# Relational graph layer: when the last table rows are zeroed, how the edges are cut into sets, and what TensorE does before its first table tile

## The diff under test

It has five parts. The zeroing of the last table tiles covers five tiles in place of six, and all of it is issued once both halves of W are back (before, three tiles were zeroed earlier). TensorE runs 18 in place of 12 matmuls on zeros at the start, and 18 more after its transposes, before the first table tile; that tile takes the products with `W_high` first and those with `W_low` last. The four sets have 48, 106, 126 and 111 columns in place of 60, 100, 124 and 107, with the stretches in which the later sets' one-hots are interleaved with the sums set anew. The second set's batches use three buffers in place of two (the third lies in memory that is free at that time). The prefix matmuls of the second set follow tiles 10 and 13 in place of 11 and 15. The load of the last 53 rows of x is split in two and moved from ScalarE's queue to SyncE's.

```diff
-NEW = (60, 100, 124, 107)
+NEW = (48, 106, 126, 111)
-PARTIAL = 6
+PARTIAL = 5
 EARLY = NB - PARTIAL
-BEGIN = (None, None, 30, sum(NEW[:2]) + 8)
-SPAN = (None, None, sum(NEW[:2]) - CARRY - RR - 2 - 30, NEW[2] - CARRY - RR - 12)
+BEGIN = (None, None, 30, SET_AT[2] + 20)
+SPAN = (None, None, SET_AT[2] - RR - 2 - BEGIN[2], SET_AT[3] - RR - 4 - BEGIN[3])
...
+        def buffer(i, b):
+            if i == 0:
+                return b % 2, b - 2 if b >= 2 else None
+            if b == 2:
+                return 2, None
+            number = BATCHES[0] + b - 3
+            if b < 2:
+                number = max(m for m in range(BATCHES[0]) if m % 2 == b)
+            return b % 3, number
...
+            sp.wait_ge(zero_ready, 1)
+            for lo, hi in ((0, 48), (48, NLAST)):
+                sp.dma_start(x_sb[lo:hi, NFULL, :], x[NFULL * P + lo:NFULL * P + hi, :]).then_inc(x_loaded[1], 16)
...
             pool.wait_ge(gath_zero, 1)
-            pool.wait_ge(bases_loaded, 16)
-            pool.wait_ge(x_loaded[1], 32)
+            pool.wait_ge(w_ready[0], 16)
+            pool.wait_ge(w_ready[1], 16)
             for q in range(EARLY, NB):
-                if q == EARLY + PARTIAL // 2:
-                    pool.wait_ge(w_ready[0], 16)
-                    pool.wait_ge(w_ready[1], 16)
                 pool.dma_start(rows[q * P:(q + 1) * P, :], gath[:, 0:TYPES, :].rearrange("p t o -> p (t o)")).then_inc(filled, 16)
...
-            act.wait_ge(zero_ready, 1)
-            act.dma_start(x_sb[0:NLAST, NFULL, :], x[NFULL * P:NODES, :]).then_inc(x_loaded[1], 16)
...
-                buf = made[0] % 2
-                if made[0] >= 2:
-                    dve.wait_ge(batch_used, made[0] - 1)
+                buf, earlier = buffer(i, b)
+                if earlier is not None:
+                    dve.wait_ge(batch_used, earlier + 1)
...
-            keep_warm(12, 7)
+            keep_warm(18, 7)
...
                 for c in range(YC):
                     if q == 0:
-                        pe.wait_ge(w_low, c + 1)
-                        if c == 0:
-                            pe.wait_ge(xT_copied, YC)
+                        pe.wait_ge(w_high, c + 1)
                     else:
                         pe.wait_ge(y_copied, YC * (q - 1) + c + 1)
                     bank = slice(c * BANK, (c + 1) * BANK)
                     nc.tensor.matmul(ps[:, c, :], xT[:, 0, q, :], W_high[:, bank], start=True, stop=False)
-                    nc.tensor.matmul(ps[:, c, :], xT[:, 0, q, :], W_low[:, bank], start=False, stop=False)
-                    nc.tensor.matmul(ps[:, c, :], xT[:, 1, q, :], W_high[:, bank], start=False, stop=True).then_inc(y_made, 1)
+                    nc.tensor.matmul(ps[:, c, :], xT[:, 1, q, :], W_high[:, bank], start=False, stop=False)
+                    if q:
+                        nc.tensor.matmul(ps[:, c, :], xT[:, 0, q, :], W_low[:, bank], start=False, stop=True).then_inc(y_made, 1)
+                if q == 0:
+                    for c in range(YC):
+                        pe.wait_ge(w_low, c + 1)
+                        bank = slice(c * BANK, (c + 1) * BANK)
+                        nc.tensor.matmul(ps[:, c, :], xT[:, 0, q, :], W_low[:, bank], start=False, stop=True).then_inc(y_made, 1)
...
-            pe.wait_ge(x_loaded[1], 32)
+            pe.wait_ge(x_loaded[1], 48)
             for g in range(1, XG):
                 transposes(g)
+            pe.wait_ge(xT_copied, 1)
+            keep_warm(18, 0)
             for q in range(NB):
                 table_tile(q)
...
-                if q == 11:
+                if q == 10:
                     block_prefix(1)
-                if q == 15:
+                if q == 13:
                     left_prefix(1)
```

More of the change, by code:

```diff
@@ L197, in rgcn @@
                             for d in range(2)]
+        spare = rank_all[:, :].bitcast(F16)
+        tile_buf = [in_tile[:, 0], in_tile[:, 1],
+                    inblk_all[:, 0:PB * TILES[1]].rearrange("p (q t u) -> p q t u", q=PB // 2, u=2)]
+        slot_buf = [[slots[:, b] for slots in (slot_hi, slot_lo)] for b in range(2)]
+        slot_buf.append([spare[:, d * PB * P:(d + 1) * PB * P].rearrange("p (q s u) -> p q s u", q=PB // 2, u=2) for d in range(2)])
+        def buffer(i, b):
[7 more added lines that the diff above has]
+            return b % 3, number
         code_f = sb("code_f", [P, 2, MOST], F32)
@@ L641, in batch @@
                 n, t = (hi - lo) // 2, TILES[i]
-                buf = made[0] % 2
-                if made[0] >= 2:
-                    dve.wait_ge(batch_used, made[0] - 1)
-                nc.vector.tensor_tensor(in_tile[:, buf, 0:n, 0:t, :], pairs(tile_h, lo, hi, t),
+                buf, earlier = buffer(i, b)
+                if earlier is not None:
+                    dve.wait_ge(batch_used, earlier + 1)
+                nc.vector.tensor_tensor(tile_buf[buf][:, 0:n, 0:t, :], pairs(tile_h, lo, hi, t),
                                         iota_tile[:, 0:t, :].unsqueeze(1).broadcast_to([P, n, t, 2]), ALU.is_equal)
@@ L650, in batch @@
                                              iota_slot[:, :, :].unsqueeze(1).broadcast_to([P, n, P, 2]), ALU.is_equal))
-                nc.vector.tensor_tensor(slot_hi[:, buf, 0:n, :, :], in_slot[:, 0:n, :, :],
+                nc.vector.tensor_tensor(slot_buf[buf][0][:, 0:n, :, :], in_slot[:, 0:n, :, :],
                                         pairs(code_hi[:, f:f + hi].bitcast(F16), lo, hi, P), ALU.mult)
-                nc.vector.tensor_tensor(slot_lo[:, buf, 0:n, :, :], in_slot[:, 0:n, :, :],
+                nc.vector.tensor_tensor(slot_buf[buf][1][:, 0:n, :, :], in_slot[:, 0:n, :, :],
                                         pairs(code_lo[:, f:f + hi].bitcast(F16), lo, hi, P), ALU.mult).then_inc(batch_ready, 1)
@@ L732, in _ @@
                     low_part(b + 2)
+            for g in range(BATCHES[0] + 2, XG):
+                low_part(g)
             dve.wait_ge(src_loaded[1], SRC_ALL)
@@ L832, in table_tile @@
                     pe.wait_ge(x_low, q // 4 + 1)
+                if q == 0:
+                    pe.wait_ge(xT_copied, YC)
                 for c in range(YC):
                     if q == 0:
-                        pe.wait_ge(w_low, c + 1)
-                        if c == 0:
-                            pe.wait_ge(xT_copied, YC)
+                        pe.wait_ge(w_high, c + 1)
                     else:
@@ L851, in place_batch @@
             def place_batch(i, b):
-                buf = placed_batches[0] % 2
+                buf = buffer(i, b)[0]
                 placed_batches[0] += 1
@@ L859, in place_batch @@
                     q, u = j % PB // 2, j % 2
-                    for d, slots in enumerate((slot_hi, slot_lo)):
-                        last = nc.tensor.matmul(ps[:, 7, d * t:(d + 1) * t], slots[:, buf, q, :, u], in_tile[:, buf, q, 0:t, u],
+                    for d in range(2):
+                        last = nc.tensor.matmul(ps[:, 7, d * t:(d + 1) * t], slot_buf[buf][d][:, q, :, u], tile_buf[buf][:, q, 0:t, u],
                                                 start=False, stop=False, skip_group_check=True)
```

## The program it belongs to

```python
weights = einsum('rb,bio->rio', coefficients, bases)      # 16 matrices of 128 x 128
out = x @ w_self.T
xc  = x[dst]                                              # 50000 rows
msg = sum over r of where(edge_type == r, xc @ weights[r], 0)
out = out.at[src].add(msg)                                # scatter-add by source node
y   = layernorm(x + out)                                  # over the 128 features
```

## Where the time went without the edit

| what | before |
|---|---|
| median of 3 runs | 610.78 us |
| profiled execution, its own time | 610.39 us |
| its span in the profile | 608.4 us |
| TensorE busy | 484.7 us (80%) |
| VectorE busy | 363.2 us (60%) |
| ScalarE busy | 331.7 us (55%) |
| GpSimd busy | 396.0 us (65%) |
| gathers on GpSimd | 391, starting from 97.6 to 598.9 us |
| bytes moved by DMA | 65.40 MB, mean 107 GB/s |

### One profiled run, no edit

How to read it: one execution, slowest core, us unless ns; L and a number is a source line. 1 busy time by engine, 2 the same in 40 slices (tenths; PEclk the granted TensorE clock), 3 DMA queues, 4 the chain that set the end, 5 groups by cost and what they waited for, 6 DMA issues and landing times.

```text
span 608.4 us, 11118 instructions
## 1 busy us (share of the span) xinstructions
PE 484.7 (80%) x3449; PEld 418.1 (69%) x3449; DVE 363.2 (60%) x1336; ACT 331.7 (55%) x776; POOL 396.0 (65%) x417
## 2 busy tenths in 40 slices
PE   7299999766976777766677777866789999999955
PEld 3278888556965656655565666855679999999854
DVE  7579878979986566646877665765322212322351
ACT  2386785300996676620047666763252667666372
POOL 6100004878777777777777777777777777777773
PEclk9689999977989898897779889999758999999976
DMA  7898887611222121221221222221222222222233
GB/s 222 311 398 364 334 366 290 247 49 43 55 52 53 53 53 52 54 53 53 52 53 52 53 53 54 53 53 52 53 55 54 54 53 53 53 53 54 53 92 95
DMA packets 26325, 65.40 MB, mean 107 GB/s; under 512 B 9030, under 2 KB 15024, under 8 KB 22304
## 3 DMA queue, kind: packets, MB, share of 16 engines
q0 software_dynamic: 13376, 31.94, 19.1%
q1 hardware_dynamic: 11226, 30.51, 13.0%
q10 hardware_dynamic: 1670, 2.26, 1.3%
HBM read 29.53 MB, written 35.15 MB: 106 GB/s over the span
## 4 chain that ended last, share of the span: by engine, by line
PE 34%; POOL 31%; DMA 15%; issue 13%; DVE 5%; ACT 1%; POOLq 0%; ACTq 0%; DVEq 0%
POOL gath L385 31%; DMA gath<-table,sidx 11%; PE ps L928 11%; PE ps L932 7%; PE ps L841 4%; PE ps L843 4%; PE ps L842 4%; PE ps L861 2%; DMA ytile<-weights 2%; DVE x_sb L710 1%; DMA bases_sb<-in_bases 1%; DVE rank L566 1%; DMA weights<-ytile 1%; PE ps L798 1%; PE ps L875 1%
## 5 line engine op out<-in xcount | busy, mean ns | idle before, releaser
L385 POOL DMA_INDIRECT gath<-table,sidx x391 | 383.3, 980 | 184.9 <-issue 105.4
L928 PE MATMUL ps<-gath,x_sb 128*128 128x128 f32 x1512 | 272.6, 324 | 80.7 <-DVE x_sb L710 42.3
L928 PEld LDWEIGHTS ps<-gath,x_sb 128*128 128x128 f32 x1512 | 224.7, 221 | 116.6 <-issue 115.9
L710 DVE TENSOR_SCALAR x_sb<-iota_row,srow 128x256 f32<-128x256 f32 x378 | 135.0, 361 | 201.8 <-PE ps L928 195.6
L461 ACT ACTIVATE slotoh<-bases_sb,code_f 128x128 f16<-128x128 f16 x510 | 162.9, 390 | 142.0 <-DVE tileoh L667 140.0
L932 PE MATMUL ps<-gath,ytile 128*128 128x128 f32 x650 | 75.7, 276 | 1.3 <-DMA gath<-table,sidx 1.0
L932 PEld LDWEIGHTS ps<-gath,ytile 128*128 128x128 f32 x650 | 73.6, 192 | 3.0 <-issue 2.8
L470 ACT ACTIVATE ytile<-iota_node,snode 128x3200 f32<-128x3200 f32 x13 | 38.5, 2963 | 65.9 <-PE ps L932 46.7
L667 DVE TENSOR_SCALAR tileoh<-one_tile,tile_f 128x136 f16<-128x136 f16 (+1 forms) x255 | 73.5, 289 | 0.0
L454 ACT COPY ytile<-ps 128x512 f32<-128x512 f32 x100 | 58.5, 590 | 22.2 <-PE ps L843 15.3
L666 DVE TENSOR_SCALAR bases_sb<-one_slot,slot_f 128x128 f16<-128x128 f16 x255 | 66.0, 260 | 0.0
(11 more groups left out here) (138 smaller groups left out, 270.1 us busy)
## 6 DMA issues: line engine op xcount, KB each, us to landing
table<-ytile SPq DMA_DIRECT2D x25, 1024.0 KB, 4.4
gath<-table,sidx POOLq DMA_INDIRECT x391, 2.6
table<-gath POOLq DMA_DIRECT2D x6, 1024.0 KB, 7.3
out<-ytile SPq DMA_DIRECT2D x6, 256.0 KB
weights<-ytile SPq DMA_DIRECT2D x2, 512.0 KB, 3.4
ytile<-weights SPq DMA_DIRECT2D x2, 512.0 KB, 12.0
bases_sb<-in_bases ACTq DMA_DIRECT2D x1, 512.0 KB, 6.2
x_sb<-in_x ACTq DMA_DIRECT2D x1, 256.0 KB, 6.7
```

What stands on the lines that cost most here:

```text
L385: nc.gpsimd.indirect_dma_start(out=gath[:, n % RG, :], out_offset=None, in_=table[:, :], in_offset=bass.IndirectOffsetOnAxis(ap=sidx[:, i, ...
L710: nc.vector.tensor_scalar(rowoh[:, m % RR, :], iota_row[:, :], srow[:, i, t:t + 1], None, ALU.is_equal).then_inc(rowoh_ready, 1)
L928: last = nc.tensor.matmul(acc[:, bass.ds(col + c * P, P)], rowoh[:, m % RR, c * P:(c + 1) * P], gath[:, n % RG, :], start=False, stop=Fals ...
```

## Measured

The edit saved 0.76% of the run time.

The kernel takes 605.94 us after the change (median of 20 runs, 602.11 to 608.89) and 610.96 us before it (median of 20 runs, 607.67 to 613.37). The ratio is 0.9924, with a 95% interval from 0.9902 to 0.9946: faster by 0.8%, about 5 us. The profiled execution took 607.82 us, with a span of 606.0 us.

A forecast was written before the change was run, and what follows sets the result against it. The prediction took GpSimd's gathers to bound the kernel from the first gather on. It summed -9 - 0.9 + 2.7 + 1 + 0.5 = -5.7 us or a little more, giving 604.5 us, range 599.5 to 608.5 us.

The forecast's parts named there:

- second class: Whole kernel: a time within 1% of the kernel before, given a chance of 0.44.
- The end moves with the first gather: GpSimd's 391 gathers keep count and pace, about 1.26 us each, so the end shifts as much as their start at 97.64 us.
- W is back 8 us earlier: Load of W at the start: without zeroed tiles sharing the DMA it takes some 4 us instead of 11.88.
- the tiles begin about 9 us earlier: TensorE's first table matmul, at 29.21 us before, waited for W_low; W_high first and no slow start bring 9 us.
- One batch less: First set, ahead of the first gather: a batch fewer gives 0.9 us more.
- VectorE's counting: Second set's counting on VectorE meets the earlier table tiles and adds 0.5 us before the first gather.
- One more tile to wait for: First gather waits for an additional table tile, adding 2.7 us at twelve matmuls a tile.
- the DMA's backlog: All five zeroed tiles behind W: 5 us more transfers, mostly caught up; 1 us added by full slots or later landing.
- little more: First gather: -5.7 us or slightly beyond that, put near 91.5 us.
- The risk on the other side: Third and fourth sets' indices ready only some ten gathers ahead, before twenty; if late, GpSimd stalls and time is 612 us.

## Review

### Why the prediction was right

The prediction was 604.5 us with a range of 599.5 to 608.5; 605.94 us lies inside. Its highest chance, 0.50, stood on faster by over 1%, and the measured 0.8% falls into its second class, within 1%.

The main cause is the order of the zeroing. While 3 MB of zeros shared the DMA with it, the load of W took 11.88 us; behind W's load, they leave it 4.72 us. With the zeroing order alone undone (three of the five tiles issued before W's load) the load took 11.59 us, the first gather went back from 92.58 to 97.85 us, and the kernel was as slow as before (ratio 1.0022, interval 0.9987 to 1.0057). With that order changed alone in the kernel before, the first gather came 4.19 us earlier and the ratio was 0.9935 (0.9897 to 0.9972).

Point by point:

- **The end moves with the first gather.** Right. The first gather came 5.06 us earlier and the medians differ by 5.0 us. That the two agree so closely is partly chance: in six traces the time from the first gather to the last was 500.8 to 503.4 us, and in the two profiled executions of before and after it differs by 1.8 us. The pace was put at about 1.26 us for a gather, which is one row's (0.96 and 0.30 us); the mean of all was 1.29 us before.
- **W is back 8 us earlier and the tiles begin about 9 us earlier, by `W_high` first and no slow start of TensorE.** Right in size. The load, put at some 4 us, took 4.72 us, the first cast of W moved by 7.98 us and tile 2's copy by 8.56 us. Moving the zeroing alone would not have given it: in the kernel before with only that changed, VectorE was still counting when W came, `W_low` was late, and tile 2's copy moved by 5.83 us. The other parts add the missing 2.73 us. Of the two causes named, the runs support the first. With three of the five zeroed tiles early again, TensorE ran its first tile at a granted clock of 0.50 but with `W_high` first, and from W's first cast to tile 2's copy it took 9.70 us, against 9.72 us in the kernel after at a clock of 1.00. So the slow start cost nothing there. ScalarE, busy until then with W and x, copies its first table bank 5.13 to 5.16 us after that cast in both. Little of the 2.73 us reaches the first gather: with six tiles zeroed in both, all the other parts together brought it 1.66 us (93.45 to 91.79), and one batch less is in that too.
- **One batch less gives 0.9 us.** Right. Before, the first tiles lay 3.60 us apart with a batch and 2.80 us without, so 0.80 us; with the old sets put back the stretch from tile 2 to tile 9 grew by 0.96 us.
- **VectorE's counting meets the earlier tiles, 0.5 us.** Smaller: the stretch from tile 9 to tile 18 took 26.03 us and 25.87 before, 0.16 us.
- **One more tile to wait for costs 2.7 us, and the DMA's backlog 1 us.** Right as sizes (2.80 us and 1.34 us), but they are not two separate costs. All of the 1.34 us came by full slots and none by later landing: from the last tile's copy to the first gather it took 10.07 us before and after. TensorE's pace for a tile was taken as the price of zeroing five and not six. With six tiles zeroed the copies waited 10.8 us for slots instead of 8.1, the tiles came 2.00 us later, and the first gather was only 0.79 us earlier. So 2.0 of the 2.8 us would have been paid anyway, as a fuller DMA.
- **The sum.** The measured terms are -8.56 (tile 2) - 0.80 (batch) + 1.34 (slots) + 0.16 + 2.80 (tile) = -5.06 us. The 1.34 is what remains of the stretch from tile 2 to tile 9, 24.17 us where it was 23.63, once the missing batch is allowed for. The terms forecast gave -5.7, which is 0.64 us too much: 0.44 at the start, 0.1 at the batch and 0.1 at the tile. The backlog was put 0.34 us too low and the counting 0.34 us too high, and that these two cancel is luck. The -5.7 was then stretched to 91.5 us for the first gather and to 6.3 us in the time; this "little more", 0.4 and 0.6 us, had no row behind it. Of the 1.08 us by which the first gather was missed (92.58 for 91.5), the stretch is the smaller part.
- **The risk on the other side, late indices for the third and fourth sets.** It didn't come. GpSimd's waits after 100 us are 0.3 us each, none for an index; the kernel before had a single one, also of 0.3 us.

The 8.1 us of waits for slots cost only 1.34 us, because they overlap. Before, ScalarE waited about 1 us for TensorE at each tile with a batch. Now the batches fall into the waits for the store, and after each wait ScalarE copies a tile in 2.06 us instead of 2.63, as its banks lie ready in PSUM.

What stays open: no run had the busy TensorE without the new order of the products, or the reverse, at the time at which W comes in the kernel after. The run with the slow TensorE got W 7 us later, when VectorE was free, so it shows that the order was enough there and not what a slow clock would cost here. The load of x on the other queue wasn't run by itself; the transposes that need it end at 18.5 us, before W's first cast at 19.79 us. Nor was the third buffer; with it, the sets and the prefixes as before, the ratio was 0.9946 (0.9905 to 0.9986) against 0.9924 (0.9902 to 0.9946) with all three new, which doesn't resolve a difference. Why 3 MB of zeros slow a load of 1 MB by 7 us wasn't tested either.

### What to carry to other kernels

A bulk write that nobody needs for 80 us should not be in flight beside a small load that everything waits for: it more than doubled the load here. Moving it behind the load doesn't remove its bytes, though: look at the DMA share of the stretch that it moves into. While that share is 1, a tile less on the engines buys less than the engines' time for it (0.8 us of 2.8 here), as something else has to be moved in its place.

When the rest of a kernel is one serial chain with a fixed pace, the time at which this chain starts is a better measure of a change than the median: with six tiles zeroed it showed 0.8 us, where the four runs of that kernel spread over 4 us (603.33 to 607.27). It is the figure of a single trace, though: in one of the six traces a single slow store moved it by 1 us, so look at the times of the tiles behind it too.

### What the runs showed of the hardware

The time from the start of the last tile's copy to the first gather was the same in five of six traces: 10.07 us before, 10.07 after, 10.09 with three tiles zeroed early, 10.07 with late zeroing alone and 10.08 with six zeroed, though the median landing of a table store was 4.4 us before and 5.7 after. The store of that tile itself took 3.8 to 3.9 us in all five. In the sixth, with the sets, buffers and prefixes as before, it took 5.7 us and the whole 11.04 us. The copy takes 2.63 us of it, and 3.5 to 3.6 us lie between the landing and the gather (2.7 us in the sixth).

One store that landed under the zeroed tiles took far longer than the median, in the chain of waits of the kernel after:

```profile
29.36 12.75 DMA table<-ytile
```

It is tile 1's, and tile 5's copy, which needs its slot, starts when it has landed. Before, the slowest of the 25 stores took 8.2 us.

TensorE's clock: the granted clock of the kernel before was 0.50 (1.2 GHz) from 20 to 28 us, after TensorE had had nothing to do from about 17.6 us on; its table matmuls then started 0.43 us apart, and 0.23 us apart at 1.00 (2.4 GHz). After the change TensorE was idle for 2.28 us before 13.38 us, and the clock was 0.50 from 15 to 17 us; 21 transposes took 4.17 us where they had taken 2.51 us. TensorE stayed busy with them and then with zeros, from 18.36 to 21.57 us, and the clock was 1.00 from 18 us on. When three tiles were zeroed early again, the same 18 matmuls were over nearly 6 us before the first tile, which found the clock down again (0.56 on average from 24 to 30 us).
